# An LSTM with residual on one core: load order, one table load and the place of preparatory vector work changed

### What does this kernel compute?

```python
xW = jnp.einsum('ntd,dg->ntg', x, Wx) + b
def step(carry, xw_t):
    prev_h, prev_c = carry
    a = xw_t + prev_h @ Wh
    i, f, o = sigmoid(a[:, :Hd]), sigmoid(a[:, Hd:2*Hd]), sigmoid(a[:, 2*Hd:3*Hd])
    g = jnp.tanh(a[:, 3*Hd:])
    next_c = f * prev_c + i * g
    next_h = o * jnp.tanh(next_c)
    return ((next_h, next_c), next_h)
out = x + hs        # hs: all next_h, (32, 512, 512)
```

### Which lines change?

SP starts the loads of Wx ahead of the second block of x, and of each weight's four tiles in the order 0, 2, 1, 3 (partition 0, 64, 32, 96) instead of 0, 1, 2, 3. TensorE opens its banks with zeros that VectorE sets in float16 tiles, not with x in float32, and need not wait for x there. ScalarE asks for Sigmoid rather than Tanh in its very first activation. In VectorE's preparation the second block of x is turned later; the two T4 subtractions stand behind the largest of Wh and ahead of its scale; the low part of the fifth weight block (T3) stands behind the scales rather than ahead of them. The low parts of the last two blocks (B22 and T4) move from behind step 0 to behind steps 1 and 2. In the first block of steps the scaling of x for block 2 and its first forms stand behind step 1, not ahead of it. No arithmetic of the result is added or left out.

```diff
--- before.py
+++ after.py
@@ -146,6 +146,7 @@
         w_scale_done = sem("w_scale_done")
         tables_done = sem("tables_done")
         h0_turned = sem("h0_turned")
+        zeros_set = sem("zeros_set")
         c_cleared = sem("c_cleared")
         bias_d_done = sem("bias_d_done")
 
@@ -255,8 +256,19 @@
         def taken(q):
             return (not isinstance(q, int) or q >= FIRST_PAIR) and within(q, NQ)
 
+        def load_weights(engine, raw, view, loaded, tiles):
+            for ch in range(NCH):
+                for j in tiles:
+                    engine.dma_start(raw[L * j:L * j + L, ch], view[ch, j]).then_inc(loaded[ch], 16)
+
+
+        TURNS = (0, 2, 1, 3)
+
         def started(value):
             return not isinstance(value, int) or value > 0
+
+        def first(n):
+            return isinstance(n, int) and n == 0
 
         def within(value, end):
             return not isinstance(value, int) or value < end
@@ -288,22 +300,16 @@
             for j in range(NJ):
                 sp.dma_start(bias_bc[L * j:L * j + B].rearrange("p (g c) -> p g c", g=4),
                              bias_view[j].partition_broadcast(B)).then_inc(bias_loaded, 16)
-            load_x(1, 1)
-            for ch in range(NCH):
-                for j in range(NJ):
-                    sp.dma_start(wx_raw[L * j:L * j + L, ch], wx_view[ch, j]).then_inc(wx_loaded[ch], 16)
+            load_weights(sp, wx_raw, wx_view, wx_loaded, TURNS)
             for j in range(NJ):
                 sp.dma_start(h0_in[L * j:L * j + B], h0_view[j]).then_inc(h0_loaded, 16)
-            for ch in range(NCH):
-                for j in range(NJ):
-                    sp.dma_start(wh_raw[L * j:L * j + L, ch], wh_view[ch, j]).then_inc(wh_loaded[ch], 16)
+            load_x(1, 1)
+            load_weights(sp, wh_raw, wh_view, wh_loaded, TURNS)
             load_res(0, 0)
             for n in range(3):
 
                 sp.wait_ge(x_turned, n + 1)
                 sp.wait_ge(xmax_done, n + 1)
-                if n == 0:
-                    sp.wait_ge(banks_opened, 8)
                 load_x(n + 2, n % 2)
 
             def block(i, n, r):
@@ -339,15 +345,16 @@
                 return nc.tensor.matmul(out, lhsT, rhs, start=False, stop=last, skip_group_check=True)
 
 
-            pe.wait_ge(x_turned, 1)
+            pe.wait_ge(zeros_set, 2)
             for b in Z + run + extra:
                 for j in range(NJ):
-                    mm = nc.tensor.matmul(b[L * j:L * j + B, :], x0_T[:, 0, 0, :],
-                                          x_in[:, 0].rearrange("p t c -> p (t c)"), start=True, stop=True)
+                    mm = nc.tensor.matmul(b[L * j:L * j + B, :], hT_hi[:, 0, :],
+                                          x_lo[:, 0].rearrange("p k s -> p (k s)"), start=True, stop=True)
                 mm.then_inc(banks_opened, 1)
 
 
             pe.wait_ge(bias_placed, TB)
+            pe.wait_ge(x_turned, 1)
             for ch in range(NCH):
                 pe.wait_ge(wx_loaded[ch], 16 * NJ)
                 raw = by_tile(wx_raw[:, ch])
@@ -528,13 +535,12 @@
 
 
             sc.wait_ge(c_cleared, 1)
-            nc.scalar.activation(tanh_c[:, 0:1], gc[:, 0, 1, 0:1], ACT.Tanh)
-            sum_of_x(0, 0, 1)
-            sum_of_x(1, 1, 1)
+            nc.scalar.activation(tanh_c[:, 0:1], gc[:, 0, 1, 0:1], ACT.Sigmoid)
             sc.wait_ge(bias_loaded, 16 * NJ)
             sc.wait_ge(banks_opened, 8)
             for s in range(TB):
                 nc.scalar.activation(Z[s][:, :], bias_bc[:, :], ACT.Copy).then_inc(bias_placed, 1)
+            sum_of_x(0, 0, 1)
             sc.wait_ge(w_scale_done, 1)
 
             def cut_wx_hi(place):
@@ -562,6 +568,8 @@
 
             for ch in range(NCH):
                 cut_wx_hi(ch)
+                if ch == 1:
+                    sum_of_x(1, 1, 1)
                 sum_of_wh(ch)
             cut_wx_hi(4)
             sc.wait_ge(w_scale_done, 2)
@@ -580,13 +588,13 @@
             scale_raw(2)
             scale_raw(3)
             set_z_unscale(0, 0)
+            sum_of_x(2, 0, 2)
             cut_wx_hi(5)
             cut_wx_hi(6)
-            sum_of_x(2, 0, 2)
 
             def block(i, n, r):
                 for s in range(TB):
-                    if not isinstance(n, int) or n * TB + s > 0:
+                    if not first(n) or s > 0:
                         sc.wait_ge(z_done, n * TB + s + 1)
                         gates(n * TB + s, s)
                         tanh_of_c(n * TB + s)
@@ -594,11 +602,13 @@
                         if taken(2 * n + 1):
                             take_p5(2 * n + 1, 1)
                             set_c21(2 * n + 1, 1)
-                        if within(n + 2, NB):
+                        if within(n + 2, NB) and not first(n):
                             scale_x(n + 2, r)
                         if within(2 * n + 2, NQ):
                             set_c11(2 * n + 2, 0)
                     if s == 1:
+                        if first(n):
+                            scale_x(n + 2, r)
                         if within(2 * n + 3, NQ):
                             cut_x_hi(2 * n + 3, n + 1, 1 - r, 1)
                         if within(2 * n + 2, NQ):
@@ -779,12 +789,13 @@
                 v.wait_ge(tables_done, 7)
 
             def prepare():
+                nc.vector.memset(hT_hi[:, 0, :], 0.0).then_inc(zeros_set, 1)
+                nc.vector.memset(x_lo[:, 0], 0.0).then_inc(zeros_set, 1)
                 nc.vector.memset(gc[:, :, 1], 0.0).then_inc(c_cleared, 1)
                 constant_tables()
                 turn_x(0, 0, 1)
                 v.wait_ge(bias_loaded, 16 * NJ)
                 nc.vector.tensor_tensor(bias_d[:, :], bias_bc[:, HW:], bias_bc[:, 0:HW], ALU.subtract).then_inc(bias_d_done, 1)
-                turn_x(1, 1, 1)
                 for ch in range(NCH):
                     largest_wx(ch)
                     if ch < 2:
@@ -797,32 +808,26 @@
                 nc.vector.transpose(h0_T[:, :, :], h0_in[:, :].rearrange("p (ch l) -> p ch l", ch=NCH)).then_inc(h0_turned, 1)
                 weight_scale(0)
                 make_t2(0)
+                cut_wx_lo(0)
                 make_t2(1)
-                cut_wx_lo(0)
+                turn_x(1, 1, 1)
                 cut_wx_lo(1)
-                make_t4(0)
-                make_t4(1)
                 cut_wx_lo(2)
                 cut_wx_lo(3)
                 largest_weight(1)
-                cut_wx_lo(4)
+                make_t4(0)
+                make_t4(1)
                 weight_scale(1)
                 scale_tables()
                 scale_block(0, 0)
                 scale_block(1, 1)
                 set_h_scale(0, 0)
+                cut_wx_lo(4)
                 cut_wh_lo(0)
                 first_forms(1, 1)
                 last_forms(1, 1)
                 cut_wh_lo(1)
                 cut_x_lo(2, 1, 0)
-
-            def prepare_on():
-
-                cut_wx_lo(5)
-                cut_wx_lo(6)
-                turn_x(2, 0, 2)
-                scale_block(2, 0)
 
             def high_part_of_h(t, a):
                 v.wait_ge(gates_done, 7 * t + 6 + a)
@@ -896,9 +901,14 @@
             def block(i, n, r):
                 for s in range(TB):
                     step(n * TB + s)
-                    if isinstance(n, int) and n == 0 and s == 0:
+                    if first(n) and s == 0:
                         cut_wh_lo(3)
-                        prepare_on()
+                        turn_x(2, 0, 2)
+                        scale_block(2, 0)
+                    if first(n) and s == 1:
+                        cut_wx_lo(5)
+                    if first(n) and s == 2:
+                        cut_wx_lo(6)
                     if s == 3 and within(n + 3, NB):
                         field_of_sum(n + 3, 1 - r)
                     add_x(i, s, r)
@@ -907,9 +917,11 @@
                     if s == 0:
                         if taken(2 * n + 1):
                             add_extra(2 * n + 1, 1)
-                        if within(n + 2, NB):
+                        if within(n + 2, NB) and not first(n):
                             first_forms(n + 2, r)
                     if s == 1:
+                        if first(n):
+                            first_forms(n + 2, r)
                         if within(2 * n + 3, NQ):
                             cut_x_lo(2 * n + 3, 1 - r, 1)
                         if within(n + 3, NB):
@@ -944,11 +956,12 @@
                 nc.gpsimd.partition_all_reduce(xmax_all[:, r:r + 1], xmax[:, :], P, bass.bass_isa.ReduceOp.max).then_inc(xmax_shared, 1)
 
             share_xmax(0, 0)
-            share_xmax(1, 1)
             for k in range(2):
                 pool.wait_ge(wmax_done, k + 1)
                 nc.gpsimd.partition_all_reduce(wmax_all[:, k:k + 1], wmax[:, k:k + 1], P,
                                                bass.bass_isa.ReduceOp.max).then_inc(wmax_shared, 1)
+                if k == 0:
```

(1 more changed line is left out.)

### What did one profiled run look like?

The page is one execution under the profiler, slowest core; times in us unless marked ns, Lnnn a source line. Parts: engine busy times, 40 slices in busy tenths (PEclk is TensorE's granted clock), DMA queues, the critical chain, the costliest instruction groups (busy, mean ns, idle before and its releaser), DMA issues.

```text
span 2574.6 us, 166329 instructions
## 1 busy us (share of the span) xinstructions
PE 2526.4 (98%) x67424; PEld 1735.4 (67%) x67424; DVE 2128.9 (83%) x8736; ACT 1537.9 (60%) x5781; POOL 47.0 (2%) x134
## 2 busy tenths in 40 slices
PE   5899999999999999999999999999999999999998
PEld 1566666666666666666666666666666666666665
DVE  6888888888888888888888888888888888888887
ACT  5665666666565665655656656565666666566664
POOL 0000000000000000000000000000000000000000
PEclk7899999999999999999999999999999999999999
DMA  7111111111111111111111111111111111111111
GB/s 156 31 47 39 37 44 42 37 39 46 37 37 45 41 37 42 44 37 38 47 38 37 45 41 37 40 45 37 37 46 40 37 43 43 37 38 47 37 37 27
DMA packets 223581, 109.84 MB, mean 43 GB/s; under 512 B 25280, under 2 KB 222528, under 8 KB 222528
## 3 DMA queue, kind: packets, MB, share of 16 engines
q1 hardware_dynamic: 223456, 109.45, 16.9%
q10 hardware_dynamic: 96, 0.03, 0.0%
HBM read 75.83 MB, written 33.55 MB: 42 GB/s over the span
## 4 chain that ended last, share of the span: by engine, by line
PE 97%; DMA 1%; DVE 1%; SPq 1%; ACT 0%; issue 0%; DVEq 0%; ACTq 0%
PE Z L339 71%; PE run L339 19%; PE extra L339 6%; DMA wh_raw<-in_Wh 1%; DVE wx_lo L756 0%; SPq L294 0%; SPq L299 0%; DVE wh_lo L761 0%; SPq L281 0%; ACT wh_lo L556 0%; ACT wh_hi L550 0%; SPq L289 0%; SPq L296 0%; ACT act L516 0%; ACT L516 0%
## 5 line engine op out<-in xcount | busy, mean ns | idle before, releaser
L339 PE MATMUL Z<-wh_hi,hT_hi 128*32 128x512 f16 x8176 | 787.8, 379 | 8.4 <-ACT Z L561 4.0
L339 PE MATMUL Z<-wh_lo,hT_hi 128*32 128x512 f16 x8176 | 787.8, 379 | 0.0
L516 ACT ACTIVATE act<-Z 128x128 f32<-128x128 f32 x1024 | 287.4, 281 | 586.7 <-PE Z L339 586.7
L339 PE MATMUL Z<-wh_hi,hT_lo 128*32 128x512 f16 x8176 | 528.4, 379 | 0.0
L527 ACT ACTIVATE tanh_c<-gc 128x64 f32<-128x64 f32 x1024 | 263.7, 258 | 308.9 <-DVE gc L855 248.6
L339 PE MATMUL run<-wx_hi,x_hi 128*32 128x256 f16 x6096 | 424.8, 273 | 17.0 <-DVE x_lo L661 12.5
L339 PE MATMUL run<-wx_lo,x_hi 128*32 128x256 f16 x6096 | 424.9, 273 | 0.0
L339 PE MATMUL run<-wx_hi,x_lo 128*32 128x256 f16 x6096 | 424.9, 273 | 0.0
L339 PE MATMUL Z<-wx_lo,x_hi 128*32 128x256 f16 x6096 | 424.6, 273 | 0.0
L339 PE MATMUL Z<-wx_hi,x_hi 128*32 128x256 f16 x6096 | 424.6, 273 | 0.0
L339 PE MATMUL Z<-wx_hi,x_lo 128*32 128x256 f16 x6096 | 424.6, 273 | 0.0
(11 more groups left out here) (90 smaller groups left out, 3986.6 us busy)
## 6 DMA issues: line engine op xcount, KB each, us to landing
x_in<-in_x SPq DMA_DIRECT2D x512, 64.0 KB, 2.1
x_res<-in_x SPq DMA_DIRECT2D x512, 64.0 KB, 2.1
out_y<-y SPq DMA_DIRECT2D x508, 64.0 KB, 1.7
wx_raw<-in_Wx SPq DMA_DIRECT2D x16, 256.0 KB, 8.9
wh_raw<-in_Wh SPq DMA_DIRECT2D x16, 256.0 KB, 20.2
bias_bc<-in_bias SPq DMA_DIRECT2D x4, 64.0 KB, 2.2
out_y<-y SPq DMA_DIRECT2D x4, 48.0 KB, 1.6
h_in<-in_h SPq DMA_DIRECT2D x4, 16.0 KB, 14.2
```

The source lines that it names most:

```text
L339: return nc.tensor.matmul(out, lhsT, rhs, start=False, stop=last, skip_group_check=True)
L516: nc.scalar.activation(half_gates(act, a)[:, 0:2], half_gates(Z[s], a)[:, 0:2], ACT.Sigmoid, scale=scale).then_inc(gates_done, 1)
```

### What were the times without the change?

| what | before |
|---|---|
| time, median of 3 runs | 2576.9 us (2575.97 to 2577.04) |
| the profiled execution: its own time | 2576.42 us |
| span of the profiled execution | 2574.6 us |
| TensorE busy | 2526.4 us (98%) |
| VectorE busy | 2128.9 us (83%) |
| ScalarE busy | 1537.9 us (60%) |
| share of TensorE in the chain that ended last | 97% |
| DMA, mean over the span | 43 GB/s |
| DMA, the first 64 us | 156 GB/s |

### What was predicted before the run?

TensorE, busy to the end from about 79 us, was taken as the bound, so only its gapless start could move. Load, scale and low parts, 1 + 1 + 1, some 3 us, gave 2573.8 us, range 2566.0 to 2576.8.

### What happened to the run time?

The kernel needs nearly the same time, 0.17% less.

The changed kernel takes 2572.06 us (median of 20 runs, 2571.03 to 2573.05); the kernel before takes 2576.51 us (median of 20 runs of that comparison, 2575.02 to 2577.85). The ratio is 0.9983 with a 95% interval of 0.9976 to 0.9989: 4.45 us, or 0.17%, faster. The profiled execution of the changed kernel took 2571.03 us, the fastest of its 20, with a span of 2569.2 us against 2574.6 us, so the two traces differ by 5.4 us, one more than the medians do.

What follows compares the result with a forecast made beforehand.

Steps and rivals of the forecast that it cites:

- three pieces of about 1 us each: Ahead of TensorE's gapless stretch: load of Wh, scale of Wh and moved low parts, 1 + 1 + 1, some 3 us.
- its first term: At the load of Wh: the new tile order raises the rate some 3%, ending the load about 1 us sooner.
- its second: On VectorE: the scale of Wh, behind the T4 subtractions instead of a T3 cut, comes about 1 us sooner.
- the loads, taken for 1 us: Full DMA engines while Wh arrives: rate of 221 GB/s up some 3%, load's end about 1 us sooner.
- a gain of up to 9 us: At the loads: tile writes overlap well, Wh lands several us sooner, ScalarE's sums set the pace; no separate chance given.
- The scale of Wh ahead of T3's low part, taken for 1 us: On VectorE: the scale no longer waits for a T3 cut ending at 53.72 us; about 1 us sooner.
- The low parts behind steps 1 and 2, taken for 4.5 us at the opening with 1 us left: Moving 4.87 us starts x products near 74.5 instead of 79.03 us; VectorE's pace leaves about 1 us by step 4.
- The giving back: Between steps 1 and 3: VectorE, with under 1 us of room per step, paces; most of 4.5 us is lost.
- The 4.65 us that the prediction read as a wait for x's forms: Ahead of step 1: ScalarE waits 4.65 us for x's forms, which held that step's gates.
- The way to a slower kernel: Between steps: cuts delay h beyond the opening's gain, about 2 us net, and turns bring nothing: 2578.5 us; no separate chance.

### Why was the prediction right, and where its sum was off?

The prediction was 2573.8 us, in 2566.0 to 2576.8 us; measured were 2572.06 us. It said that the change could only move the moment from which TensorE runs without gaps, that three pieces of about 1 us each would be left of it, and that the time would stay within 0.2%. The frame held: behind step 4's start the traces before and after take 2482.6 and 2482.7 us, and the gain is 4.45 us, 0.17%. The sum of 3 us was short: its first term was too small by 2.4 us, and its second too large by 1.1 us, so the two misses in part cancel. That the middle of the forecast lies within 1.7 us of the time owes something to luck.

- **The main cause: the loads, taken for 1 us, measured 3.4 us in the traces and 2.9 us in the times.** With the tile order and the place of the x block both taken back the kernel took 2575.12 us, 1.59 us under before where the whole change is 4.45 us under, and the scale of Wh came at 53.20 us instead of 49.83. The step that failed is "I expect the turns to raise that rate by some 3%, about 1 us of the load's end". The turns raised it from 216 to 225 GB/s to 229 to 238 GB/s, some 7%, and brought the landing forward by 2.2 us: with the order 0, 1, 2, 3 put back, the last sum of Wh started at 47.27 us instead of 45.04, and the kernel took 2574.38 us, 2.0 us of the gain less. 1 MB of Wx is 4.80 us behind the last before (maxima starting at 13.44 and 18.24 us) and 4.42 us as changed (11.68 and 16.10 us). The order 0, 2, 3, 1 fell back to 220 to 222 GB/s. It changes the half of the partitions only at every second load, as 0, 1, 2, 3 does, so it is the change of half at every load that raises the rate.
- **The Trainium skill's page "SBUF — State Buffer"** says, in its section on the DMA port swizzle, that partitions 0 to 63 are all on the same 8 of 16 ports, with an asymptote of about 218 GB/s; the section "Can I just issue two DMAs to hit both halves?" has a gain of only 6% for two loads at partitions 0 and 64. The rates of the traces are close to both: 215 to 225 GB/s with two neighbours in one half, 229 to 238 GB/s (some 7% more) with none. The runs show that the halves matter, not that the ports are the reason, and why overlap of the halves isn't larger no run here shows.
- **The place of the x block was left out of the sum.** The prediction counted only that Wh keeps its place in the queue. But ScalarE has eight cuts and sums between the scale of Wx and the last sum of Wh, 14.8 us in the changed kernel (30.24 to 45.04 us), and they tie with the load. With the x block alone back ahead of Wx the scale of Wx came 2.2 us later, Wh had landed at 45.76 us and its last sum waited for ScalarE until 47.05 us: 2574.04 us. With the turns alone in the kernel before it was the same, 45.50 us against 46.13 us, and the kernel took 2574.96 us. Neither load change gets its whole worth without the other. This also closes the way to a gain of up to 9 us that the prediction kept open, Wh several us sooner with ScalarE's sums as the pace: ScalarE was the pace already at a landing 3.2 us sooner, with 0.06 us between the end of its cut and the last sum.
- **The scale of Wh ahead of T3's low part, taken for 1 us, came 0.9 us sooner and was given back.** With both loads as before the scale came at 53.20 instead of 54.09 us. But T3's low part, 2.48 us of VectorE, then stands between the scale and x's forms and the cuts of Wh: ScalarE waits 2.60 us for the forms instead of 0.20. The table load of 1.28 us that stood just behind that wait is gone, and takes about half of it back. From the scale to the last part of Wh in step 1 it is 17.66 us before (54.09 to 71.75) and 18.65 us after (49.83 to 68.48), and the same two lengths come in the runs: 17.66 us with the turns alone, which keep the old order and the table load, 18.65 to 18.66 us in all others. The term should have been zero: an item moved behind the point that one watches is still ahead of the point that counts. No run puts T3's place or the first activation back alone, so the split between them is read from the two timelines.
- **The low parts behind steps 1 and 2, taken for 4.5 us at the opening with 1 us left, left 1.2 to 1.8 us, and more in the profiled execution.** From the last part of Wh in step 1 to step 4 it is 20.21 us before and 19.00 us with the order 0, 1, 2, 3, with the x block put back and with both; in these the clock rose late. It is 17.98 us in the profiled execution as changed, where the clock rose sooner. With the low parts and forms alone put back it is 20.80 us, and the kernel took 2573.86 us against its own kernel before at 2576.81 us, so 1.5 us of the gain went. The giving back went as forecast: VectorE busy 4.64 and 4.79 of 5 us, TensorE waiting 1.27 and 1.31 us for h at steps 3 and 4. The 4.65 us that the prediction read as a wait for x's forms are ScalarE's wait for the scales of x, which VectorE computes behind the low parts: the delay of the low parts once more, seen from ScalarE.
- **The sum as measured in the traces:** loads 3.4, scale, T3 and table load together -0.1 (0.9 - 1.0), low parts 1.2: 4.5 us with the later rise of the clock, against 4.45 us by the medians. The sooner rise makes it 5.5 us in the profiled execution. The medians divide it as 2.9 us for the loads and 1.6 us for the rest; the half microsecond between the two ways of dividing stays open.
- **The banks don't show.** They are opened by 5 us instead of 15 us, but ScalarE's wait for the scale of Wx, 21.30 us, covers that.
- **The way to a slower kernel, cuts between steps that delay h by more than the opening won, did not come.** The opening had won 5.4 us beyond the sooner last part of Wh (8.63 - 3.27), and the stretch from the x products behind step 2 to step 4 grew by 4.45 us. Of the 2.2 us left in the profiled execution 1.3 us are the x products behind step 1 at the higher clock, so the move itself stayed ahead by only about 1 us.
- The prediction's own sums are off by little: 3 us under 2576.9 us is 2573.9 us, 2 us over it 2578.9 us, and 9 us under it 2567.9 us, where it has 2573.8, 2578.5 and a lower bound of 2566.0 us.

### What carries over to other kernels?

Where tiles of 32 partitions have to be loaded one by one and the DMA engines are full, let neighbours in the queue lie in different halves of the partitions; here that was worth 7% of the rate and 2.0 us. Ahead of a pipeline that then runs without gaps, look for the second pace just behind the first (here ScalarE's cut, which ended 0.06 us ahead of the last sum): a gain on one alone is cut short by the other. Count a moved item at the point where the gapless stretch begins, not where it stood, and when that stretch starts in the clock's climb, expect a microsecond of difference between one trace and the medians.

### What did the runs show of the hardware?

The rate depends on the half of the partitions that neighbouring loads go to: 215 to 225 GB/s in stretches of 10 us with the half changed at every second load, whichever order does that, 229 to 238 GB/s with a change at every load, at a DMA share of 1.00 to 1.06 in both. Loading 256 KB of x in pieces of 512 bytes ahead of Wx rather than behind it made Wh land later with the same bytes ahead of it: 1.1 us with the tiles in order (48.43 against 47.30 us), 0.7 us with the turns (45.76 against 45.06 us); the traces don't settle why. With Sigmoid rather than Tanh as the first activation the second table load, 1.28 us, was gone. The clock rose from 0.50 to 1.00 between 67 and 83 us, in kernels with the same work on TensorE at 68, 71, 74, 75 and 77 us. From the scale of Wh to step 4 that made 36.6 us in the first two and 37.7 us in the other three.
